# Second edge layer of a graph network: VectorE makes the one-hots of the next group ahead of the present group's messages

**Profile.** One profiled execution on the slowest core, in us unless ns is written; L12 is line 12 of the kernel. 1 busy time (PEld: TensorE's weight loads), 2 busy tenths in 40 slices (PEclk: granted clock), 3 DMA queues, 4 the chain that ended last, 5 costly groups with the idle time before them and its releaser, 6 DMA issues. The chain is left out here.

```text
span 4289.2 us, 66207 instructions
## 1 busy us (share of the span) xinstructions
PE 2186.8 (51%) x16733; PEld 1793.4 (42%) x16734; DVE 2516.6 (59%) x6636; ACT 678.4 (16%) x1414; POOL 1851.7 (43%) x1973
## 2 busy tenths in 40 slices
PE   3667999400555555566444423445566653345530
PEld 2457999400444444454322212334455542234310
DVE  5454554688444444454479994445577753445688
ACT  1400000255111111111122220000033420000031
POOL 1267776200456555555600007777500027777300
PEclk9755555555555655566676665555555555555765
DMA  4734443211555666666533321111100011111013
GB/s 118 242 98 119 119 109 95 65 58 58 94 87 94 109 102 106 111 115 115 81 127 145 145 95 27 29 28 29 20 36 36 36 36 29 29 29 29 12 32 57
DMA packets 571900, 332.74 MB, mean 78 GB/s; under 512 B 434472, under 2 KB 506327, under 8 KB 571832
## 3 DMA queue, kind: packets, MB, share of 16 engines
q1 hardware_dynamic: 477192, 276.23, 23.6%
q0 software_dynamic: 94080, 55.29, 10.4%
q10 hardware_dynamic: 560, 0.40, 0.0%
HBM read 195.40 MB, written 136.35 MB: 77 GB/s over the span
## 5 line engine op out<-in xcount | busy, mean ns | idle before, releaser
L712 POOL DMA_INDIRECT A<-tab,idx x1176 | 1136.5, 966 | 398.8 <-issue 289.7
L804 POOL DMA_INDIRECT agg<-ACC,idxs x392 | 612.5, 1562 | 463.0 <-ACT ACC L995 314.4
L1745 DVE TENSOR_TENSOR ACC<-ACC,psum 128x98 f32 (+5 forms) x1176 | 358.4, 305 | 692.1 <-PE psum L1319 373.2
L1319 PE MATMUL psum<-A,oneh 128*128 128x48 bf16 x6960 | 430.8, 214 | 307.3 <-DMA A<-tab,idx 261.3
L1199 PE MATMUL psum<-A 128*128 128x49 f32 x2320 | 522.4, 414 | 71.8 <-DVE A L1731 42.6
L1199 PEld LDWEIGHTS psum<-A 128*128 128x128 f32 x2320 | 505.3, 331 | 88.9 <-DVE A L1731 57.5
L1319 PEld LDWEIGHTS psum<-A,oneh 128*128 128x128 bf16 x6960 | 343.6, 114 | 350.5 <-issue 203.8
L702 POOL COPY idx<-gsrc 128x4 int32 (+1 forms) x294 | 59.5, 202 | 854.6 <-DMA tab<-A 430.7
L1217 PE MATMUL psum<-ident,ACC 128*80 128x128 f32 x196 | 61.2, 416 | 700.1 <-DMA ACC<-srcemb 700.1
L1316 PE MATMUL psum<-oneb,oneh 128*128 128x1 bf16 x1160 | 179.4, 175 | 318.1 <-DMA A<-tab,idx 223.7
L1892 DVE TENSOR_SCALAR oneh<-A,pw 128x512 bf16<-128x512 f16 x292 | 92.0, 370 | 415.9 <-DMA ACC<-srcemb 415.9
(11 more groups left out here) (287 smaller groups left out, 3628.1 us busy)
## 6 DMA issues: line engine op xcount, KB each, us to landing
agg<-A SPq DMA_DIRECT2D x196, 200.0 KB
ACC<-agg SPq DMA_DIRECT2D x112, 350.0 KB, 5.4
A<-srcrow SPq DMA_DIRECT2D x98, 256.0 KB, 3.4
A<-tab,idx POOLq DMA_INDIRECT x1176, 2.5
tab<-ACC SPq DMA_DIRECT2D x49, 324.0 KB, 2.2
tabh<-oneh SPq DMA_DIRECT2D x28, 504.0 KB, 2.9
tab<-A SPq DMA_DIRECT2D x28, 504.0 KB, 2.9
tab<-A SPq DMA_DIRECT2D x49, 288.0 KB, 2.1
```

Of the source, the lines that this page charges most:

```text
L712: pool.indirect_dma_start(to(g * Q + k), None, table[:, :], bass.IndirectOffsetOnAxis(ap=idx[:, g, k:k + 1], axis=0)).then_inc(s_ga[g * Q ...
L804: pool.indirect_dma_start(aggs[k][:, :], bass.IndirectOffsetOnAxis(ap=idxs[:, g, k:k + 1], axis=0), osum[g][:, k, 0:C1], None, compute_op= ...
L1319: mm = pe.matmul(psum[:, 2 * g + k // 2, at:at + H], oneh[:, g * Q + k, tile[w]], gatb[:, g * Q + k, b, :], start=b == 0, stop=b == PARTS - 1)
L1745: link(V.tensor_tensor(a, a, ps, ALU.add))
```

**Starting point.**

- time before, median of 3 runs: 4289.78 us (4288.81 to 4290.54)
- profiled execution, its own time: 4290.95 us
- its span: 4289.2 us
- busy in the span: PE, DVE, ACT, POOL: 51%, 59%, 16%, 43%
- first and last one-hots of the second edge layer (L1892): 1082.3 us, 2108.5 us
- granted TensorE clock, mean: 0.568

**Reference program.**

```python
src, dst = (edge_index[0], edge_index[1])
gate = jax.nn.silu(edge_attr @ W1.T + b1) @ W2.T + b2
ei = emb[atom_z[src]]
ej = emb[atom_z[dst]]
adapt_logit = jnp.sum(ei * (ej @ adaptW.T), axis=-1, keepdims=True)
gate = gate + adapt_logit
cw = jnp.where(distances < CUTOFF, 0.5 * (jnp.cos(jnp.pi * distances / CUTOFF) + 1.0), 0.0)
mj = node_mult[dst]
msg = gate * h[dst] * (cw * mj)[:, None]
agg = jax.ops.segment_sum(msg, src, num_segments=N)
tot = jax.ops.segment_sum(mj, src, num_segments=N)
agg = agg / jnp.clip(tot, 1e-08, None)[:, None]
```

**Change tried.** In DVE's loop over the groups, the one-hots of the next group are made ahead of the messages of the present one; before, the one-hots of the group after the next were made behind those messages. Only the first group's one-hots are made ahead of the loop. The functions called are as they were, and so are all other engines' programs.

```diff
                 def body(it, s=0, w=0, after=0):
                     own.renew()
                     for g in range(2):
+                        a = S.next(it, g)
+                        if inside(a[0]) and not (after is None and g == 1):
+                            onehots1(S, *a, w if g == 0 else after)
                         messages1(S, it, g)
-                        if after is not None and inside(it + 1):
-                            onehots1(S, it + 1, g, after)
                         b = S.prev(it, g)
                         if inside(b[0]):
                             targets1(S, *b)
                     own.renew()
                 own.renew()
                 onehots1(S, 0, 0, SEL[0][2])
-                onehots1(S, 0, 1, SEL[0][2])
```

**Predicted.** The prediction took GpSimd's scatters and their landings as a bound almost as long as VectorE's path through the loads. 4290 less 8 to 16 us, and a little for shifted traffic, gave 4276 us, 4240 to 4292 in 8 of 10 cases.

**After the run.** The kernel now needs 0.91% more time.

The changed kernel takes 4328.92 us (median of 4 runs, 4327.22 to 4330.02), the kernel before 4289.5 us beside it: ratio 1.0091, 95% interval 1.0074 to 1.0109. It is about 39 us slower. The profiled execution took 4330.02 us, its span is 4328.2 us.

The account below looks back on a forecast made before the run.

Parts of the forecast that it names:

- swap of targets and one-hots: On VectorE (DVE), targets n-1 now precede one-hots n+2, so targets move into the 415.9 us idle for loads.
- the shorter lead of the one-hots: In VectorE's (DVE's) loop, said to be only a reordering with the targets; the one-hots still wait for the same loads.
- The chain through the loads: VectorE's messages, load, one-hots, targets, messages: claimed to lose 0.8 us a group, at most 78 us over 98 groups.
- The chain of scatters: GpSimd's four scatter DMAs, 7.1 us, then their landing: unshortened in 72 of 98 groups; the other 26 save 8 to 16 us.
- The sum: Whole kernel: 4290 less 8 to 16 us, and a little for shifted traffic, gives 4276 us.
- shifted traffic: Faster loads may move traffic away from the scatters' landing; counted as a little saved, without a figure.
- The way to slower: Earlier loads collide with scatters, lengthening the landing 0.2 us a group, about 20 us, for 4305 us; slower had chance 0.07.

**Why the prediction was wrong.**

The prediction was 4276 us, 4240 to 4292; the change made the kernel slower, 4328.92 us.

**The main cause.** GpSimd adds each group's sums to HBM with a scatter of four DMAs, and the next scatter waits for these to land. The change moves SyncE's loads to the end of each scatter, where their traffic lengthens that landing. Before, the loads were issued 1.8 us after a scatter's start, in the changed kernel 5.3 us after it, beside its last DMA. The gap from the last DMA to the next scatter grew from 3.48 to 3.96 us in the mean, and from 2.79 to 3.76 us where no slot load (the large load of table rows, once in two groups) was there to lengthen it anyway. With VectorE's order as changed and the loads released by a small copy on GpSimd, the kernel took 4294.63 us with the loads 2.0 us after the scatter's start and 4400.69 us with them 5.7 us after it. With the loads at 5.3 us but 232 of their 528 KB a group left out, the changed kernel lost its whole excess (ratio to the kernel before 0.9986 in place of 1.0091), while VectorE still idled 382.8 us for the copy of the sums. That last match is partly chance: the kernel before was not run with the same loads cut, and the gaps without a slot load came down only to 3.37 us.

**What the change is.** The prediction read it as a swap of targets and one-hots on VectorE, with the shorter lead of the one-hots without weight of its own. That held: with each group's loads held back until GpSimd began a scatter, so that the one-hots came later still, the kernel took 4246.1 us against 4274.55 us of the kernel before on that chip.

**The chain through the loads.** The prediction had one chain run over VectorE's messages, the loads that they release, the one-hots and the targets, and let it lose 0.8 us a group. It did get shorter than the chain of scatters: VectorE's wait for loads ahead of the one-hots fell from 415.9 to 65.2 us.

**The chain of scatters.** The prediction held that landings set the scatters' start in 72 of 98 groups, that the swap would not shorten them, and that earlier targets would save 8 to 16 us in the other 26 groups. That was about right. Before, 19 scatters started 1.04 to 1.06 us after their targets were done, with gaps 0.7 us longer than the other gaps without a slot load (3.22 against 2.52 us); in the changed kernel there are none, worth an estimated 13 us. The first scatter also began 5.6 us sooner. After the change 92 of 98 copies of the sums waited for a landing.

**The step that failed.** The sum took the landing as a constant that the swap leaves alone, and counted shifted traffic as "a little" to the good. It was the one term that moved the wrong way: the gaps grew by 46 us in all, net of what the targets gave back. What was not asked: where does VectorE wait once the loads no longer hold it? Its next wait is the copy of the sums, which the landing of a scatter frees, as it frees the next scatter. VectorE idled 398.0 us there after the change. That locks messages and the release of the loads to a fixed place in every scatter, 5.3 us after its start, and this is a bad one. Before, the wait for the loads kept VectorE behind, and 78 of 94 groups of loads fell in a scatter's first 2.2 us.

**The way to slower.** The prediction named the mechanism (loads that start earlier, and collide with the scatters' landing) but priced it at 0.2 us a group and 4305 us and gave it 0.07. (With the gain lost, 20 us on 4290 is 4310.) Measured were 0.48 us a group in the net. The trace of the kernel before held a price: gaps with a slot load beside them were 4.26 us, those without 2.79 us, so 1.5 us of landing went with a large load beside it.

**What stays open.** Why late traffic lengthens the landing and early traffic does not was not taken apart, between the shared DMA engines and the memory. Nor is it known why the loads at 5.7 us cost so much more (gaps without a slot load of 4.33 us) than those at 5.3 us (3.76 us). The Trainium skill, "DMA: Bandwidth & Descriptors", section "Issuing engines are not separate DMA queues", says that DMAs issued from GpSimd and from SyncE run on the same 16 DMA engines and interleave. The runs agree so far: loads issued by SyncE lengthen the landing of GpSimd's scatters, by amount and by place. The granted TensorE clock between 1100 and 2120 us was 0.59 before and 0.56 in the changed kernel, a little above the lower of its two levels (1.2 of 2.4 GHz) in both, with TensorE busy 593 and 592 of these 1020 us. With the loads at 2.0 and at 5.7 us it was 0.59 and 0.57, and no run here tests whether it adds to the loss.

**What to carry to other kernels.**

When a change frees an engine from one wait, find the wait that catches it next, and what event ends that one: everything the engine releases, DMA issues above all, will be locked in step with that event. Where a chain waits for a DMA to land, try the issue of other DMAs at its beginning, not at its end; here a wait added to the loads in the changed kernel made it 0.66% faster than the kernel before the change. Treat a landing as a time that depends on what travels beside it, and read its two prices from the groups with and without such company before calling it constant.

**What was not expected of the hardware.**

A semaphore that GpSimd's program raised between two indirect DMAs was no mark of where the DMAs are: placed ahead of the fourth, it released loads 0.9 us after the first had started, with 5.6 us expected. The same increment hung on the end of a small copy behind the third DMA released them at 5.7 us. That copy showed 0.77 us in the profile and cost next to nothing (behind the first DMA, in another run): the step from the end of the DMA before it to the start of the one behind it grew from 0.30 to about 0.37 us (1640.40 + 1.55 to 1642.32).
